# The first attention layer of a four-layer graph network: values and their products in two PSUM banks of their own, queries and keys by turns in two others

**Trace summary.** One profiled execution on the slowest core, in us unless ns is written; L12 is line 12 of the kernel. 1 busy time (PEld: TensorE's weight loads), 2 busy tenths in 40 slices (PEclk: granted clock), 3 DMA queues, 4 the chain that ended last, 5 costly groups with the idle time before them and its releaser, 6 DMA issues. The chain is left out here.

```text
span 5982.1 us, 87960 instructions
## 1 busy us (share of the span) xinstructions
PE 4661.5 (78%) x20762; PEld 3053.5 (51%) x20762; DVE 4691.2 (78%) x11177; ACT 2829.8 (47%) x5609; POOL 3472.0 (58%) x3345
## 2 busy tenths in 40 slices
PE   7899969999879978568755777577776688998665
PEld 2355534444478867447654322233333576776555
DVE  8999946666657744894476999699988578998998
ACT  0588823333357733123201777467666233333777
POOL 0477747777700067767676666577776677775000
PEclk9899979999989989659977888799887899999777
DMA  7332345555579967767676888666654576776998
GB/s 307 78 49 49 48 117 158 154 146 153 153 285 364 360 194 218 200 205 216 196 225 206 309 306 307 220 166 167 162 153 133 172 221 215 229 229 216 335 337 296
DMA packets 608830, 1234.41 MB, mean 206 GB/s; under 512 B 178196, under 2 KB 400294, under 8 KB 608708
## 3 DMA queue, kind: packets, MB, share of 16 engines
q1 hardware_dynamic: 263284, 480.55, 28.5%
q10 hardware_dynamic: 191856, 439.37, 19.3%
q0 software_dynamic: 153568, 313.14, 18.9%
HBM read 813.28 MB, written 492.25 MB: 218 GB/s over the span
## 5 line engine op out<-in xcount | busy, mean ns | idle before, releaser
L1503 POOL DMA_INDIRECT node_g<-sums,node_idx x782 | 812.2, 1039 | 328.0 <-issue 215.4
L918 DVE TENSOR_TENSOR_SCAN hyp_acc<-hyp_keep,hyp_acc,hyp_turn 128x512 f32<-128x512 bf16 x392 | 480.0, 1266 | 381.4 <-PE hyp_turn L874 377.6
L855 POOL DMA_INDIRECT hyp_rows<-sums,hyp_meta x588 | 591.2, 1005 | 247.5 <-issue 167.0
L874 PE MATMUL hyp_turn<-ident,hyp_rows 128*128 128x128 f32 x1568 | 278.7, 336 | 303.8 <-DMA hyp_rows<-sums,hyp_meta 243.5
L855 POOL DMA_INDIRECT hyp_rows<-nodes,hyp_meta x196 | 197.2, 1006 | 522.5 <-DMA hyp_keep<-keep_dst 465.8
L874 PEld LDWEIGHTS hyp_turn<-ident,hyp_rows 128*128 128x128 f32 x1568 | 224.3, 173 | 367.7 <-DMA hyp_rows<-sums,hyp_meta 247.1
L887 PE MATMUL hyp_row<-w_W,hyp_acc 128*128 128x256 f32 x1568 | 361.3, 385 | 0.0
L594 POOL DMA_INDIRECT records_dst<-rec,rank x196 | 194.7, 993 | 277.2 <-ACT rank L524 221.4
L1535 PE MATMUL node_y<-w_Ws,node_x_T 128*128 128x256 f32 x1564 | 349.9, 381 | 0.3 <-DVE node_res L1662 0.3
L1535 PE MATMUL node_y<-wT_W_root,node_x_T 128*128 128x256 f32 x1564 | 349.4, 380 | 0.0
L994 ACT ACTIVATE hyp_res<-hyp_row,hyp_meta 128x256 f32<-128x256 f32 x392 | 164.3, 470 | 390.7 <-PE hyp_row L887 390.7
(11 more groups left out here) (419 smaller groups left out, 13737.7 us busy)
## 6 DMA issues: line engine op xcount, KB each, us to landing
sums<-hyp_res ACTq DMA_DIRECT2D x196, 512.0 KB
nodes<-node_res ACTq DMA_DIRECT2D x130, 768.0 KB
node_x<-nodes SPq DMA_DIRECT2D x130, 768.0 KB
att_spread<-expo SPq DMA_DIRECT2D x392, 128.0 KB
gat_spread<-expo SPq DMA_DIRECT2D x196, 256.0 KB, 5.0
delta<-fill_rows ACTq DMA_DIRECT2D x65, 768.0 KB
node_x<-in_x_dram SPq DMA_DIRECT2D x65, 768.0 KB
node_g<-delta SPq DMA_DIRECT2D x65, 768.0 KB
```

Source lines behind the costliest of these rows:

```text
L855: pool.indirect_dma_start(out=rows[u][:, t, :], out_offset=None, in_=table, in_offset=bass.IndirectOffsetOnAxis(ap=meta[u][:, IDX + t:IDX ...
L874: ins = pe.transpose(turn_ps[u % WB][:, h, t * P:(t + 1) * P], rows[u][:, t, h * P:(h + 1) * P], k.ident[:])
L918: dve.tensor_tensor_scan(acc[u][:, h, :], keep[u][:], turn_ps[u % WB][:, h, :], acc[(u - 1) % SL][:, h, CH - 1:CH], ALU.mult, ALU.add).the ...
L1503: pool.indirect_dma_start(out=g_in[u][0:parts, j, :], out_offset=None, in_=sums, in_offset=bass.IndirectOffsetOnAxis(ap=idx[u][0:parts, j: ...
```

**Starting point.**

- median of 3 runs: 5989.81 us (5989.5 to 5995.42)
- profiled execution: 5983.93 us
- its span on the core: 5982.1 us
- mean granted TensorE clock: 0.885
- busy share: TensorE, VectorE, ScalarE, GpSimd: 78%, 78%, 47%, 58%
- the attention stage of the change: begins at 811 us of the span

**Task.**

```python
q = (x @ Wq + bq).reshape(n, H, C)
k = (x @ Wk + bk).reshape(n, H, C)
v = (x @ Wv + bv).reshape(n, H, C)
alpha = jnp.einsum('ehc,ehc->eh', q[dst], k[src]) / jnp.sqrt(jnp.float32(C))
amax = jax.ops.segment_max(alpha, dst, num_segments=n)
ex = jnp.exp(alpha - amax[dst])
denom = jax.ops.segment_sum(ex, dst, num_segments=n)
attn = ex / denom[dst]
msg = (v[src] * attn[:, :, None]).reshape(-1, H * C)
out = jax.ops.segment_sum(msg, dst, num_segments=n)
return out + x @ Ws + bs
```

**Change tried.** Values have two PSUM banks, one for each half of the features; ScalarE adds their bias in place, and VectorE's products with the spread factors are written in place too, so that the SBUF tiles `value` and `part` go away. Queries and keys use two banks, whose roles swap from chunk to chunk: both query products and the second key product of a chunk are in one, the first key product in the other. The denominators' transposes share the scores' bank. The waits follow the new owners of the banks. In the order of the engines, TensorE's value products move from behind the destination rows' transposes to the end of the step, and the first transposes back from behind the values to between the second query and the second key product; ScalarE copies the values after the exponentials; VectorE inverts the denominators first.

```diff
--- before.py
+++ after.py
@@ -1037,18 +1037,18 @@
         res = sb("res", [P, TPC, C])
         src_T, dst_T = sb("src_T", [P, H, CH], slots=NEAR), sb("dst_T", [P, H, CH], slots=NEAR)
         query, prod = sb1("query", [P, H, CH]), sb1("prod", [P, H, CH])
-        value = sb("value", [P, H, CH], slots=NEAR)
         top_m = sb("max", [heads, CH + 1], slots=NEAR)
         gap = sb1("gap", [heads, CH])
         diff, expo = sb("diff", [heads, 2, CH], slots=NEAR), sb("expo", [heads, 2, CH], slots=NEAR)
         spread = sb("spread", [P, H, 2, CH], slots=NEAR)
         den, inv = sb("den", [heads, CH], slots=NEAR), sb("inv", [P, TPC, heads], slots=NEAR)
-        part, acc = sb1("part", [P, H, CH]), sb("acc", [P, H, CH], slots=NEAR)
+        acc = sb("acc", [P, H, CH], slots=NEAR)
         sel, ones = sb1("sel", [P, H, heads]), sb1("ones", [P, H * heads])
         value_bias = sb1("value_bias", [P, H])
         turn_ps = ps("turn", [P, H, CH])
-        proj_ps = [ps(f"proj{n}", [P, CH]) for n in range(3)]
-        score_ps, den_ps, back_ps = ps("score_ps", [P, CH]), ps("den_ps", [P, CH]), ps("back", [P, 2, C])
+        proj_ps, value_ps = ([ps(f"{n}{h}", [P, CH]) for h in range(H)] for n in ("proj", "value"))
+        score_ps, back_ps = ps("score_ps", [P, CH]), ps("back", [P, 2, C])
+        den_ps = score_ps
         T = lambda n, per=1, lead=SL: Tally(nc, f"{name}_{n}", per, lead)
         loaded = [T(f"loaded{u}", 32, 0) for u in range(SL)]
         put_in = [T(f"put_in{u}", 16, 0) for u in range(SL)]
@@ -1160,42 +1160,41 @@
 
                 def project(bank, weight, half, rhs, done):
                     for h in range(H):
-                        ins = pe.matmul(proj_ps[bank][:], weight[:, h, half * P:(half + 1) * P], rhs[:, h, :],
+                        ins = pe.matmul(bank[:], weight[:, h, half * P:(half + 1) * P], rhs[:, h, :],
                                         start=(h == 0), stop=(h == H - 1))
                     ins.then_inc(done.sem, 1)
 
                 def ask(c, u, turn, half):
                     pe.wait_ge(in_T.sem, in_T.at(c))
                     if half == 0:
-                        pe.wait_ge(multiplied.sem, multiplied.at(c - 1))
+                        pe.wait_ge(multiplied.sem, multiplied.at(c - 1, 1))
                     else:
-                        pe.wait_ge(value_out.sem, value_out.at(c - 1))
-                    project((2, 1)[half], k.w["Wq"], half, dst_T[u % NEAR], asked)
+                        pe.wait_ge(query_out.sem, query_out.at(c, 1))
+                    project(proj_ps[u % 2], k.w["Wq"], half, dst_T[u % NEAR], asked)
 
                 def key(c, u, turn, half):
                     if half == 0:
-                        pe.wait_ge(value_out.sem, value_out.at(c - 1, 1))
-                    else:
-                        pe.wait_ge(query_out.sem, query_out.at(c, 1))
-                    project((0, 2)[half], k.w["Wk"], half, src_T[u % NEAR], keyed)
-
-                def values(c, u, turn, half):
-                    if half == 0:
-                        pe.wait_ge(multiplied.sem, multiplied.at(c, 1))
+                        pe.wait_ge(multiplied.sem, multiplied.at(c - 1))
+                        project(proj_ps[1 - u % 2], k.w["Wk"], half, src_T[u % NEAR], keyed)
                     else:
                         pe.wait_ge(query_out.sem, query_out.at(c))
-                    project(half, k.w["Wv"], half, src_T[u % NEAR], valued)
+                        project(proj_ps[u % 2], k.w["Wk"], half, src_T[u % NEAR], keyed)
+
+                def values(c, u, turn, half):
+                    pe.wait_ge(ran.sem, ran.at(c - 1, half + 1))
+                    project(value_ps[half], k.w["Wv"], half, src_T[u % NEAR], valued)
 
                 def scores(c, u, turn):
                     pe.wait_ge(multiplied.sem, multiplied.at(c))
                     pe.wait_ge(gapped.sem, gapped.at(c - 1))
+                    pe.wait_ge(inverted.sem, inverted.at(c - 2, 1))
                     for h in range(H):
                         ins = pe.matmul(score_ps[0:heads, :], sel[:, h, :], prod[:, h, :], start=(h == 0), stop=(h == H - 1))
                     ins.then_inc(scored.sem, 1)
 
                 def turn_denominators(c, u, turn):
                     pe.wait_ge(summed.sem, summed.at(c))
-                    pe.wait_ge(inverted.sem, inverted.at(c - 1, 1))
+                    pe.wait_ge(gapped.sem, gapped.at(min(c + 1, NCH - 1) if isinstance(c, int) else c + 1))
                     pe.sem_inc(pe_beat, 1)
                     for t in range(TPC):
                         ins = pe.transpose(den_ps[:, t * heads:(t + 1) * heads], den[u % NEAR][:, t * P:(t + 1) * P],
@@ -1214,10 +1213,10 @@
                             ins = pe.transpose(back_ps[:, t, h * P:(h + 1) * P], acc[u % NEAR][:, h, at], k.ident[:])
                     ins.then_inc(back.sem, 1)
 
-                chunks(pe, SL, (0, turn_src), (-1, scores), (0, turn_dst), (-1, partial(values, half=0)),
-                       (-1, partial(values, half=1)), (-3, partial(turn_back, n=0)), (0, partial(ask, half=0)),
-                       (0, partial(key, half=0)), (0, partial(ask, half=1)), (0, partial(key, half=1)),
-                       (-3, partial(turn_back, n=1)), (-2, turn_denominators))
+                chunks(pe, SL, (0, turn_src), (-1, scores), (0, turn_dst), (0, partial(ask, half=0)), (0, partial(key, half=0)),
+                       (0, partial(ask, half=1)), (-3, partial(turn_back, n=0)), (0, partial(key, half=1)),
+                       (-3, partial(turn_back, n=1)), (-2, turn_denominators), (-1, partial(values, half=0)),
+                       (-1, partial(values, half=1)))
 
             @block.scalar
             def _(act):
@@ -1238,14 +1237,13 @@
                 def copy_query(c, u, turn, half):
                     act.wait_ge(multiplied.sem, multiplied.at(c - 1, half + 1))
                     act.wait_ge(asked.sem, asked.at(c, half + 1))
-                    act.activation(query[:, half, :], proj_ps[(2, 1)[half]][:], ACT.Identity, bias=k.col["bq"][:, half:half + 1]
+                    act.activation(query[:, half, :], proj_ps[u % 2][:], ACT.Identity, bias=k.col["bq"][:, half:half + 1]
                                    ).then_inc(query_out.sem, 1)
 
                 def copy_value(c, u, turn, half):
-                    act.wait_ge(parted.sem, parted.at(c - NEAR))
                     act.wait_ge(valued.sem, valued.at(c, half + 1))
-                    act.activation(value[u % NEAR][:, half, :], proj_ps[half][:], ACT.Identity,
-                                   bias=value_bias[:, half:half + 1]).then_inc(value_out.sem, 1)
+                    act.activation(value_ps[half][:], value_ps[half][:], ACT.Identity, bias=value_bias[:, half:half + 1]
+                                   ).then_inc(value_out.sem, 1)
 
                 def exponentials(c, u, turn):
                     act.wait_ge(diffed.sem, diffed.at(c))
@@ -1253,9 +1251,8 @@
                     act.wait_ge(ran.sem, ran.at(c - NEAR))
                     act.activation(expo[u % NEAR][:], diff[u % NEAR][:], ACT.Exp, scale=scale).then_inc(exped.sem, 1)
 
-                chunks(act, SL, (0, copy_src), (0, copy_dst), (-1, partial(copy_value, half=0)),
-                       (-1, partial(copy_value, half=1)), (0, partial(copy_query, half=0)), (0, partial(copy_query, half=1)),
-                       (-1, exponentials))
+                chunks(act, SL, (0, copy_src), (0, copy_dst), (0, partial(copy_query, half=0)), (0, partial(copy_query, half=1)),
+                       (-1, exponentials), (-1, partial(copy_value, half=0)), (-1, partial(copy_value, half=1)))
 
             @block.vector
             def _(dve):
@@ -1272,7 +1269,7 @@
                     dve.wait_ge(scored.sem, scored.at(c - 1))
                     dve.wait_ge(query_out.sem, query_out.at(c, half + 1))
                     dve.wait_ge(keyed.sem, keyed.at(c, half + 1))
-                    dve.scalar_tensor_tensor(prod[:, half, :], proj_ps[(0, 2)[half]][:], k.col["bk"][:, half:half + 1],
+                    dve.scalar_tensor_tensor(prod[:, half, :], proj_ps[(1 - u % 2, u % 2)[half]][:], k.col["bk"][:, half:half + 1],
                                              query[:, half, :], ALU.add, ALU.mult).then_inc(multiplied.sem, 1)
 
                 def exponents(c, u, turn):
@@ -1314,10 +1311,10 @@
                         dve.wait_ge(back.sem, back.at(c - NEAR))
                         dve.wait_ge(ran.sem, ran.at(c - 1))
                     dve.wait_ge(value_out.sem, value_out.at(c, h + 1))
-                    dve.tensor_tensor(part[:, h, :], spread[now][:, h, 1, :], value[now][:, h, :], ALU.mult
+                    dve.tensor_tensor(value_ps[h][:], spread[now][:, h, 1, :], value_ps[h][:], ALU.mult
                                       ).then_inc(parted.sem, 1)
                     dve.wait_ge(parted.sem, parted.at(c, h + 1))
```

(4 more changed lines are left out.)

**After the run.** New time over old: 1.0071, so slower.

The changed kernel takes 6033.99 us (median of 4 runs, 6030.33 to 6035.97) where the kernel before took 5989.66 us beside it: a ratio of 1.0071, 95% interval 1.0054 to 1.0088. It is slower by 44 us. The profiled execution has a span of 6028.5 us against 5982.1 us.

The account below looks back on a forecast made before the run. TensorE was to bound the first layer's attention at 15.4 + 1.3 + 0.6 = 17.3 us a chunk against 16.35, over 44 chunks +42 us, cut to +38 for overlap: 6028 us, 8 times in 10 between 6002 and 6048.

Parts of the forecast that it names:

- TensorE's work is unchanged and the two stalls add to it: First layer's attention, TensorE: 15.4 us a chunk stays, stalls add 1.3 and 0.6 us, making 17.3 us a chunk.
- GpSimd drops out as the limit: First layer's attention: GpSimd, allowed 17.0 us a chunk in later stretches, falls behind TensorE as limit; its gains are worth nothing.
- VectorE's chain is shorter: First layer's attention: about 11 us from start of scores to first division, before the 12 us at which TensorE asks.
- The sum: First layer's attention: 44 chunks times (17.3 - 16.35) gives +42 us; overlap at the ends leaves +38 us.
- The strongest way to the other side: First layer's attention: TensorE's queue covers both stalls, GpSimd transfers shrink to 1.0 us; 15.8 us a chunk, 5965 us; faster: 0.06.

**Why the prediction was right.**

**The main cause.** In the changed kernel TensorE is the engine that sets the pace of the attention stage, because two latencies that other matrix products used to cover now stand open in each of the 49 chunks. Without the stalls TensorE needs 15.4 us a chunk, with them 17.46 us, more than GpSimd, which set 17.0 us in most of the stage before. It waits 1.10 us for ScalarE's copy of the transposed destination rows, which the first query product needs at once since the value products were moved from there to the end of the step; and it waits 0.40 us for ScalarE's copy of the query, since the second key product goes to the bank from which that copy reads. The stage went from 861 to 911 us and the kernel from 5989.7 to 6034.0 us. With the value products put back into the first gap, taking those of one chunk earlier, and all the new banks kept, a chunk went from 17.46 to 16.05 us and the kernel took 0.9967 times the time of the one before.

**TensorE's work is unchanged and the two stalls add to it.** This step held. The prediction put TensorE's work at 15.4 us a chunk and the stalls, with their hand-overs, at 1.3 and 0.6 us, 17.3 in all. Measured: 17.46 us. Taking the first stall away, with the value products back in the gap, gave back 1.41 us; the same order with the query and the key in separate banks, in the kernel before, ran 0.67 us shorter; what is left is 15.4 us. Each term is somewhat more than the idle time that the trace shows for it. In the changed kernel 2.19 us pass from the start of the destination rows' transposes to the first query product; before, the value products followed 0.93 us after that start:

```profile
1207.36 3.60 PE L1163 MATMUL att_proj<-att_src_T,w_Wv 128*128 128x512 f32 x8
```

That is 1.26 us, and the first four query products then take 1.98 instead of 1.88 us. The second stall is made up alike: the key product starts 1.01 us after the transposes back where it was 0.44 us with the two banks separate, and takes 0.10 us more.

**GpSimd drops out as the limit.** This held too. Before, GpSimd's indirect transfers followed one another without a pause, 17.0 us for the 12 of a chunk, and TensorE ran at 15.4 us only as long as gathered rows were in store. Now GpSimd waits 68.7 of 680 us for index loads, and its gathers stay two chunks ahead. Its shorter transfers are worth nothing as long as TensorE needs 17.46 us: with values and products put back into SBUF the transfers grew from 1.04 to 1.15 us and the stage stayed at 911 us. That left GpSimd little room: 12 of them with their gaps are 17.4 us.

**VectorE's chain is shorter.** The prediction gave it 11 us from the start of the scores to the first division, of the 12 us at which TensorE asks for the result. In the trace the scores start at 1212.02, the division ends at 1222.71 and TensorE's second transposes back start at 1224.11: 10.7 and 12.1 us. VectorE waits 5.2 us a chunk for scores.

**The sum.** The prediction took 16.35 us for a chunk before, an average of a fast and a slow part, and 44 chunks between the ends, (17.3 - 16.35) x 44 = 42 us, and made it 38 us for overlap at the ends. The stage became 50 us longer. From the first chunk's copy to the last one's there are 48 intervals, 16.45 us each before and 17.46 us now, which is 49 us, and the ends added 2 us: there was no overlap to take off, and nearly every chunk counts. With 17.46 us in place of 17.3 the prediction's own sum gives 49 us. So the mechanism held, while the size was 12 us short for the stage. For the kernel it was only 6 us short (38 against 44), and that is in part luck: in the traces the stages that the change leaves alone were together 4 us shorter, which no run here explains.

**What the prediction did not say** is how the loss divides. The new order alone, in the kernel before, cost 22 us and 16 us of the stage, although it holds the larger stall: it took TensorE from 15.4 to 16.8 us a chunk, and GpSimd had allowed only 17.0 us in most of the stage anyway. TensorE could run at 16.8 us only out of rows gathered ahead, as GpSimd took 17.2 us a chunk there. The second stall is smaller, but all of it comes on top of that: from 877 to 911 us of the stage. The strongest way to the other side, 5965 us at about 15.8 us a chunk, would have needed the stalls to be covered. When the larger one was covered, a chunk took 16.05 us and the kernel 5960 us, beside 5979 us for the kernel before.

**What to carry to other kernels.**

Before work is moved along an in-order engine, write beside each gap what it was covering: the producer's own end, the copy on the other engine, and the hand-over. A product that reads a copy of the work just ahead of it pays that copy in full, and so does one that writes to the bank from which a copy still reads. Compare the new period with that of the next slowest engine, because a stall is free up to there and costs all of its length beyond. Look whether the slower engine's work is done ahead of time: as long as its lead shrinks, the pace that the profile shows is not yet its pace. And where an index load or a gather on GpSimd sets the pace, look at which of VectorE's instructions read two inputs from SBUF beside it.

**What the runs showed of the hardware.**

The length of an indirect transfer's issue on GpSimd depends on what VectorE runs beside it. In the two kernels that differ only in where the values and their products lie, the mean over the three kinds was 1.04 us with one of the inputs in PSUM and 1.15 us with both in SBUF. The 1.04 us are not free of it either, as the scan of the denominators has both inputs in SBUF in every kernel. In the changed kernel, from 860 to 1620 us, the 35 transfers that began during that scan took 1.50 us on average, the 86 that began during a scan of the numerators, with one input in PSUM, 0.99 us. A transfer that began 0.58 us after a scan of 1.28 us with both inputs in SBUF took 1.52 us. In the changed kernel one that began during the denominators' scan took 1.39 us, and one beside a scan with one input in PSUM the usual length (start us, duration us):

```profile
1216.70 1.27 DVE L1296 TENSOR_TENSOR_SCAN att_den<-att_expo,att_den 8x512 f32<-8x512 f32 x1
...
1217.42 1.39 POOL L1100 DMA_INDIRECT delta<-att_res,att_put  x1 [1.37 <-DMA att_put<-meta_dst]
...
1218.59 1.28 DVE L1317 TENSOR_TENSOR_SCAN att_acc<-att_spread,att_acc,att_value 128x512 f32<-128x512 f32 x1
...
1219.12 1.01 POOL L1100 DMA_INDIRECT delta<-att_res,att_put  x1 [0.30 <-issue]
```

The Trainium skill, "SBUF — State Buffer", section "SBUF: two separate sides", says that VectorE and GpSimd share one pair of SBUF ports under an exclusive lock, which a VectorE instruction with two SBUF inputs takes for its whole length while GpSimd's reads wait. By that rule, the trace agrees: the transfer of 1.52 us was 0.5 us longer than usual, with 0.70 us of the scan left when it began, and that of 1.39 us was 0.4 us longer, with 0.55 us left. The section also says that whichever of the two starts first blocks the other. With values and products in SBUF, at 1215.92 us a transfer began 0.04 us ahead of a VectorE product with two SBUF inputs and took 1.03 us, as the rule has it; but the product took 0.68 us, no more than elsewhere, so here VectorE was not held up.

In the kernel before, this lengthening was about 12 x 0.09 = 1.1 us a chunk (transfers of 1.12 us on average against 1.03 us in the kernel with the values put back). As GpSimd was the limit of most of that stage, this is the most likely source of the 19 us by which the kernel with the values put back beats it. But no run here took the SBUF inputs alone out of the kernel before, so this last step is argued and not shown.
